# Summing the gathered expert rows of the last four chunks on TensorE

### What is the reference?

```python
def ffn(x):
    xt = x.reshape(-1, 128)
    shared = silu(xt @ sg_w.T) * (xt @ su_w.T) @ sd_w.T
    probs = sigmoid(xt @ router_w.T + routing_bias)
    topk_p, topk_idx = top_k(probs, 2)
    w = scatter(topk_idx, topk_p / sum(topk_p))
    h = silu(einsum('th,eih->tei', xt, wg)) * einsum('th,eih->tei', xt, wu)
    routed = einsum('te,teh->th', w, einsum('tei,ehi->teh', h, wd))
    return (shared + routed).reshape(x.shape)
...
x = layernorm(x + ffn(x))
```

### Which lines change?

Chunks 6, 4, 7 and 5 (`BY_PRODUCT`) are no longer added up by VectorE. Behind its last ordinary product TensorE opens one PSUM bank a chunk with the product of the identity and the chunk's `acc` (four times `open_sum`), and then closes each with the products of the identity and the two chosen rows (`close_sum`), accumulated in the bank. The statistics on VectorE and the normalisation on ScalarE read the bank instead of `acc`. Three of the four chunks stand one step later in the programs of VectorE and ScalarE.

```diff
-GATHERED_AT = {0: 34, 1: 36, 3: 38, 2: 40, 6: 45, 4: 46, 7: 47, 5: 49}
+GATHERED_AT = {0: 34, 1: 36, 3: 38, 2: 40, 6: 46, 4: 47, 7: 48, 5: 49}
...
+BY_PRODUCT = [f for f in GATHERED_AT if f not in FILLED and f not in IN_TIME]
...
+        def summed_in(f):
+
+            of = [ps_x[:], ps_r_bank[:], ps_gu[0][:, 0, :], ps_gu[0][:, 1, :]][BY_PRODUCT.index(f)]
+            return of if len(of.shape) == 3 else of[:, 0:CN].rearrange("p (t d) -> p t d", d=D)
+
+        def final(f, t):
+            return summed_in(f)[:, t, :] if f in BY_PRODUCT else acc[:, f * CT + t, :]
...
-                    act.activation(result[place % RESULTS][:, t, :], acc[:, f * CT + t, :], ACT.Identity, bias=shift[f][:, t:t + 1],
+                    act.activation(result[place % RESULTS][:, t, :], final(f, t), ACT.Identity, bias=shift[f][:, t:t + 1],
                                    scale=rstd[f][:, t:t + 1]).then_inc(f_result, 1)
...
-                    step(f"stats{t}", dve.bn_stats, stats[f][:, t, :], acc[:, f * CT + t, :])
+                    step(f"stats{t}", dve.bn_stats, stats[f][:, t, :], final(f, t))
...
             def combine(f, n):
                 step = end_step(f)
                 dve.wait_ge(chosen[f], 16)
-                if f not in IN_TIME and f not in FILLED:
-                    dve.wait_ge(y_out, SHARED_AT[2 * f + 1] + 1)
...
-                for f in [f for f, when in GATHERED_AT.items() if when == n]:
+                for f in [f for f, when in GATHERED_AT.items() if when == n and f not in BY_PRODUCT]:
                     combine(f, n)
                 for f in [f for f, when in END_AT.items() if when == n]:
+                    if f in BY_PRODUCT:
+                        dve.wait_ge(f_summed[f], 1)
...
+            def open_sum(f):
+
+                pe.wait_ge(y_out, SHARED_AT[2 * f + 1] + 1)
+                pe.wait_ge(rows_moved, PAIRS)
+                pe.wait_ge(p_dve[FINAL], picked(FINAL, "earlier"))
+                pe.wait_ge(hiddens, len(SEQUENCE))
+                pe.matmul(summed_in(f), ident[:], acc[:, chunk(f), :], start=True, stop=False)
+
+            def close_sum(f):
+
+                pe.wait_ge(chosen[f], 16)
+                pe.matmul(summed_in(f), ident[:], chosen_y[f][:, :, 0, :], start=False, stop=False)
+                pe.matmul(summed_in(f), ident[:], chosen_y[f][:, :, 1, :], start=False, stop=True).then_inc(f_summed[f], 1)
...
+            for f in BY_PRODUCT:
+                open_sum(f)
+            for f in BY_PRODUCT:
+                close_sum(f)
```

More of the change, by code:

```diff
@@ L1434, in expert_phase @@
                                   for t in range(2 * pair, 2 * pair + 2)] + ["var_eps", "shift"])
+    END_OF = [[name for name in END if f not in BY_PRODUCT or name not in ("first", "second")] for f in range(CHUNKS)]
     LATE_TILES = (CHUNKS - LATE) * CT
@@ L1472, in expert_phase @@
         ps_x = ps("ps_x", [P, CT, P])
-        ps_r = ps("ps_r", [P, 3, SHARE_TILES[FINAL], EXPERTS])
+        ps_r_bank = ps("ps_r", [P, BANK])
+        ps_r = ps_r_bank[:, 0:3 * SHARE_TILES[FINAL] * EXPERTS].rearrange("p (k t e) -> p k t e", k=3, e=EXPERTS)
         x_loaded, l_dve, l_powered, l_tokens, l_logits = (
@@ L1486, in expert_phase @@
         f_dve = [sem(f"f_dve{f}") for f in range(CHUNKS)]
+        f_summed = [sem(f"f_summed{f}") for f in range(CHUNKS)]
         f_rstd, f_result, out_stored = sem("f_rstd"), sem("f_result"), [sem(f"out_stored{p}") for p in range(RESULTS)]
@@ L1589, in power @@
             def power(f):
-                pool.wait_ge(f_dve[f], nth(END, "var_eps"))
+                pool.wait_ge(f_dve[f], nth(END_OF[f], "var_eps"))
                 pool.tensor_tensor(rstd[f][:], rstd[f][:], st["half"][:, 0:CT], ALU.pow).then_inc(f_rstd, 1)
@@ L1641, in normed @@
                 place = results.index(f)
-                act.wait_ge(f_dve[f], nth(END, "shift"))
+                act.wait_ge(f_dve[f], nth(END_OF[f], "shift"))
                 after(act, out_stored[place % RESULTS], 16 * (place // RESULTS))
                 for t in range(CT):
-                    act.activation(result[place % RESULTS][:, t, :], acc[:, f * CT + t, :], ACT.Identity, bias=shift[f][:, t:t + 1],
+                    act.activation(result[place % RESULTS][:, t, :], final(f, t), ACT.Identity, bias=shift[f][:, t:t + 1],
                                    scale=rstd[f][:, t:t + 1]).then_inc(f_result, 1)
@@ L1680, in end_step @@
             def end_step(f):
-                return Steps(dve, END, f_dve[f], lambda n: n)
+                return Steps(dve, END_OF[f], f_dve[f], lambda n: n)
             def end_pair(f, pair):
```

### What does the profiler show before the change?

One profiled execution on the slowest core, in us unless ns is written; L12 is line 12 of the kernel. 1 busy time (PEld: TensorE's weight loads), 2 busy tenths in 40 slices (PEclk: granted clock), 3 DMA queues, 4 the chain that ended last, 5 costly groups with the idle time before them and its releaser, 6 DMA issues. The chain is left out here.

```text
span 693.7 us, 12429 instructions
## 1 busy us (share of the span) xinstructions
PE 606.7 (87%) x3994; PEld 326.9 (47%) x3994; DVE 487.4 (70%) x1332; ACT 430.6 (62%) x597; POOL 375.9 (54%) x430
## 2 busy tenths in 40 slices
PE   2588999999999999999999979999979999999940
PEld 1233333244454245454343434457767777667840
DVE  3656787877887488977679796588746686336773
ACT  4676988777867976667875756644613644434433
POOL 3558555646345554433424677723773557777822
PEclk9999999999999999999999999999989999999985
DMA  9335205950000000000000011100032231435152
GB/s 259 151 126 188 65 1 160 312 161 2 0 7 1 1 18 4 16 5 17 16 1 6 17 32 39 45 16 4 10 97 53 79 83 58 117 105 183 57 182 61
DMA packets 56558, 47.76 MB, mean 69 GB/s; under 512 B 27392, under 2 KB 53664, under 8 KB 55840
## 3 DMA queue, kind: packets, MB, share of 16 engines
q1 hardware_dynamic: 45408, 35.63, 17.8%
q0 software_dynamic: 4352, 9.05, 3.8%
q10 hardware_dynamic: 6736, 2.30, 1.3%
HBM read 35.29 MB, written 28.98 MB: 93 GB/s over the span
## 5 line engine op out<-in xcount | busy, mean ns | idle before, releaser
L942 ACT ACTIVATE prob<-ps_s 128x1024 f32<-128x1024 f32 x320 | 308.4, 1024 | 103.2 <-PE ps_s L1300 70.5
L1342 PE MATMUL ps_v<-prob,va 128*32 128x512 f32 x1152 | 151.7, 609 | 1.5 <-POOL prob L830 1.3
L1300 PE MATMUL ps_s<-qs,ks 32*128 32x512 f16 x576 | 99.2, 390 | 21.9 <-ACT prob L942 13.9
L1585 POOL DMA_INDIRECT y_rows<-y,to_row x72 | 70.3, 976 | 39.9 <-DVE y L1706 21.9
L1300 PEld LDWEIGHTS ps_s<-qs,ks 32*128 32x128 f16 x576 | 24.5, 91 | 131.0 <-ACT prob L942 87.2
L830 POOL TENSOR_SCALAR_AFFINE_SELECT prob<-prob 128x1024 f32<-128x1024 f32 x64 | 68.8, 1094 | 22.9 <-ACT prob L942 22.7
L1091 DVE STREAM_TRANSPOSE sums<-ps_v 128x512 f32<-128x512 f32 x62 | 44.8, 723 | 47.8 <-PE ps_v L1336 27.1
L1618 ACT ACTIVATE gated<-ps_gu 128x512 f32<-128x512 f32 x46 | 27.5, 597 | 78.7 <-PE ps_gu L1813 62.4
L1813 PE MATMUL ps_gu<-weights,rows_t 128*128 x144 | 68.1, 595 | 0.0
L1336 PE MATMUL ps_v<-prob,vd 128*128 128x256 f32 (+1 forms) x292 | 60.2, 355 | 4.5 <-DVE marked L1112 3.8
L1336 PEld LDWEIGHTS ps_v<-prob,vd 128*128 128x128 f32 x292 | 50.0, 194 | 16.0 <-DVE prob L1119 7.6
(11 more groups left out here) (229 smaller groups left out, 1049.6 us busy)
## 6 DMA issues: line engine op xcount, KB each, us to landing
x_rows<-in_blank SPq DMA_DIRECT2D x8, 2112.0 KB, 12.6
rows<-x_rows SPq DMA_DIRECT2D x72, 66.0 KB, 2.0
chosen_y<-y_rows SPq DMA_DIRECT2D x8, 512.0 KB, 5.3
weights<-in_weights SPq DMA_DIRECT2D x1, 3456.0 KB, 13.7
vd<-v_rows SPq DMA_DIRECT2D x128, 4.0 KB
out<-result ACTq DMA_DIRECT2D x8, 256.0 KB, 2.2
marked<-in_hidden SPq DMA_DIRECT2D x3, 512.0 KB, 5.5
r_in<-in_hidden SPq DMA_DIRECT2D x6, 256.0 KB, 2.9
```

What stands on the lines that cost most here:

```text
L942: act.activation(probs_at(n, 0, SLOT_COLS), scores_at(n, 0, SLOT_COLS), ACT.Exp, scale=HD ** -0.5 / GAIN ** 2).then_inc(exped, 1)
L1300: last = pe.matmul(scores_at(n, j * BANK, BANK).rearrange("p (r q) -> p r q", r=REP), ks[b % QUERY_BATCHES][rows, kt * P:(kt + 1) * P], qs ...
L1342: last = pe.matmul(bank[g * VW:(g + 1) * VW, :, :], va[b % VALUE_BATCHES][:, kt, g, :], probs_at(n + g // 2, g % 2 * BANK, BANK).rearrange ...
L1585: pool.indirect_dma_start(y_rows, bass.IndirectOffsetOnAxis(ap=to_row[:, m, t:t + 1], axis=0), y[m][:, t, :], None).then_inc(y_sent[half_o ...
```

### How fast was the old version?

| | |
|---|---|
| device time of three executions | 695.70, 699.59, 701.11 us; median 699.59 us |
| span of the profiled execution | 693.7 us (its own device time was not recorded apart from the three) |
| TensorE busy over the span | 606.7 us, 87% |
| VectorE busy | 487.4 us, 70% |
| ScalarE busy | 430.6 us, 62% |
| GpSimd busy | 375.9 us, 54% |
| chain of waits: GpSimd's scatter of `y_rows` (line 1585) | 5% of the span |
| chain of waits: loads of `chosen_y` | 1% of the span |

### What did the forecast say?

VectorE was taken to bound the kernel after TensorE's last ordinary product: 673.1 + 4 x 2.4 = 682.7 us for the last rstd. ScalarE's two remaining chunks brought 686.6 against 686.74, so 699.4 us was predicted, range 696.0 to 702.0.

### Did it help?

The kernel needs nearly the same time, 0.47% less.

Over 12 executions each the changed kernel took 696.12 us (median; 694.75 to 700.30), the kernel before 699.78 us (695.70 to 702.28): ratio 0.9953, 95% interval 0.9932 to 0.9974. By the ratio that is 3.3 us or 0.47% faster, at least 1.8 us by the interval (the medians lie 3.7 us apart).

A forecast was written before the change was run, and what follows sets the result against it.

The forecast's parts named there:

- ScalarE must still do two chunks ... The gain is given back: At the end, chunk 7's shift stands behind chunk 5's statistics; ScalarE ends at 686.6 us against 686.74, so time stays.
- VectorE's 1.1 us: At the end on VectorE: the last rstd comes at 682.7 us, 1.1 us earlier than 683.77.
- The first of TensorE's four sums: Behind TensorE's last ordinary product: six products of 0.86 us make the first sum ready at 672.9 us, with handover 673.1.
- 4 x 2.4 us: VectorE's statistics of the last four chunks, about 2.4 us each, following the first sum without waiting for further sums.
- The products start 0.86 us apart: TensorE's 128x512 products at the end cost 0.86 us each at full clock, three products a chunk.
- The rival for slower: TensorE's clock falls to 0.50, the twelve products take 1.72 us each, time about 707 us; slower by over 1%: 0.06.
- the 5.7 us that VectorE's eight additions took: Additions taken off VectorE, 1.42 us a chunk over four chunks, not all of it on the path.

### Why was the prediction right in its range and wrong in a step?

The prediction gave 699.4 us (696.0 to 702.0) and no change beyond 1%; measured were 696.12 us and a ratio of 0.9953 (0.9932 to 0.9974). The time lies in the range, at its lower edge, and the change is smaller than 1%. But a gain of zero was argued, and there is one. That the time fell inside the range is luck: it did so by 0.12 us, and the range is nearly as wide as the spread of the kernel before over its twelve executions (695.70 to 702.28 us).

*The main cause.* The end of this kernel follows GpSimd's last instruction: in nine traces, of the two kernels and of variants of them, the span ended 8.76 to 8.84 us behind it. GpSimd's last work is the power of -1/2 of the last chunk, released by VectorE's statistics. With the additions moved to TensorE this power ended 15.62 us behind TensorE's last ordinary product in place of 17.54, and the span 24.46 us behind it in place of 26.33. That is 1.8 us, read from the traced execution of the change and a second traced one of the kernel before, in which the granted TensorE clock dipped alike ahead of the end (0.91 at 40 to 60 us, 0.83 at 420 to 440). VectorE began its first statistics later than in the first trace of the kernel before (5.19 us behind that product in place of 3.25), but went from there to its last rstd, the variance that the last power works on, in 9.34 us in place of 12.81. Which engine the end follows was tested on the changed kernel. A write of 1.38 us on GpSimd behind its last power moved GpSimd's end and the kernel's by 1.32 us; 1.64 us of writes on VectorE behind its last shift moved the kernel's end by nothing; taking two normalisations off ScalarE moved ScalarE's end by 0.66 us and the kernel's by 0.05, less than the 0.1 to which spans are read.

*The step that failed: "ScalarE must still do two chunks ... The gain is given back".* The prediction held that ScalarE, with two chunks left to normalise behind the last statistics, would end as late as before, and the kernel with it. The mechanism it named is there: the shift of chunk 7 stands behind chunk 5's statistics, and ScalarE's last chunk queues 0.51 us. What failed is that ScalarE's last end was taken for the kernel's. ScalarE ends 6.0 to 7.0 us ahead of the span's end (7.6 with GpSimd lengthened), and that distance changed from kernel to kernel, while GpSimd's did not: a sign that could have been had only from more than one trace. It was a sign alone, as VectorE's last shift kept its distance too (8.57 to 8.65 us ahead of the span's end in the six traces taken before VectorE was lengthened), until the writes told the two apart. ScalarE's end was also put too late, at 18.9 us behind TensorE's last product (686.6 - 667.7) where 18.17 was measured, 0.9 and 1.3 us sooner than in the two traces of the kernel before (19.03 and 19.42): not even on ScalarE was the gain given back.

*The step that was mis-sized: VectorE's 1.1 us.* The prediction had VectorE's last rstd come 1.1 us sooner. The first of TensorE's four sums was forecast 5.2 us behind TensorE's last product (672.9 - 667.7) and the statistics 5.4 behind; they started at 5.19. Four chunks of statistics were put at 4 x 2.4 us and took 9.34. So the last rstd came at 14.53 in place of the forecast 15.0, against 16.06 in the trace that the forecast rested on: 1.5 us. In that trace, moreover, the loads had been issued 3.53 us ahead of TensorE's last product; in the trace of the change and in the second one of the kernel before it was 3.0. The kernel before pays for such a delay: with the loads held back 1.7 us, and issued over 2.95 us in place of 2.01, its end came 2.8 us later, while the changed kernel with its loads held back 1.0 us kept its end at 24.42 us: the four opening products stand ahead of the first use of a load anyhow, and only the last closing pair waited, 0.82 us, for a sum that VectorE was not yet ready to take.

*What held.* The products start 0.86 us apart at a granted clock of 1.00 (2.4 GHz) from 670 to 680 us; TensorE went into them from its busy stretch and had no gap. The rival for slower, a granted clock of 0.50 (1.2 GHz) during the products, did not come. That some of the 5.7 us that VectorE's eight additions took would be lost to its wait for TensorE held as well: VectorE sat idle 4.73 us.

*How much is shown.* Of the 3.3 us that the ratio gives, 1.5 to 1.9 us are seen at the end. Order and products share them: with only the new step numbers GpSimd's end came at 16.76 us, 0.78 us sooner than in the second trace of the kernel before (0.39 than in the first), and the products bring 1.14 more; the first part rests on one trace, and its time (ratio 1.0012, 0.9996 to 1.0028) doesn't confirm it. The remaining 1.4 to 1.8 us were not found in any trace. Two pairs of executions, one of the kernel before and one with the change in each, met like dips: TensorE's last ordinary product ended at 669.47 and 669.54 us in the one, at 667.71 and 667.84 in the other (the change with VectorE lengthened), so nothing was gained ahead of the end, and the spans differed by 1.8 and 1.4 us. The runs also show that the rest needn't be the change's: an unchanged copy measured 1.0019 (1.0000 to 1.0039) against itself, and the kernel's executions differ by 6 us with the mean granted clock. The medians of the kernel before in its five groups of 10 or more executions were 697.39, 697.51, 697.71, 699.74 and 699.78 us, two of them, 697.71 and 699.74, on one chip in one run, and the change was measured against the highest; against the first three, taken in later runs, its 696.12 us would be a gain of 1.3 to 1.6 us. Four kernels with the same end stretch of 24.4 to 24.5 us (the change, and it with the loads held back, with VectorE lengthened and with ScalarE shortened) measured 0.9953, 0.9983, 0.9996 and 0.9973, on the mean 0.9976 or 1.7 us, which is what the end gives. That the clock's dips make up the whole rest is argued, not shown.

The Trainium skill ("Runtime: NRT & Kernel Launch", section "The ~15µs preamble/postamble breakdown") says that behind a kernel comes a barrier that waits for all engines, then resets of semaphores and DMA rings, some 5 us in all by its figures (1.5 + 1.5 + 2, an estimate). In these traces 8.8 us passed from GpSimd's last instruction to the end of the span, and GpSimd's was not the last to end: ScalarE's last normalisation ended 1.2 to 2.8 us behind it in every trace. The measurement decides. What fills the 8.8 us, and why GpSimd's end counts and not ScalarE's, shows in no trace and stays open.

### What carries over to other kernels?

Before a gain is called lost behind an engine, find out which engine's end the kernel's end follows: compare its distance to each engine's last instruction over several traces; an engine with a constant distance is a candidate (here GpSimd and VectorE both were), and a dummy write behind each candidate's last work tells which it is. A stage that waits for a load is shortened by filling the wait with work of an idle engine, here the four opening products, and the end then no longer moved when the loads came 1.0 us later. Where dips of the clock spread the times by 6 us, a change of 2 us is read from two traces with the same dips, counted from a common event; here the medians of one unchanged kernel lay 2.4 us apart.

### What did the hardware show?

The span ended 8.76 to 8.84 us behind GpSimd's last instruction in all nine traces, whether that was a power on 128x4 (eight traces) or a write of zeros (one), and regardless of ScalarE's last end (6.0 to 7.0 us ahead of the span's end, 7.6 with GpSimd lengthened).

Reading PSUM in place of SBUF made ScalarE's four normalisations of 128x128 shorter, 1.51 us in place of 1.65 (35 ns each), and left VectorE's statistics nearly as they were, 0.63 us for two in place of 0.61. The Trainium skill ("Perfetto Trace Analysis", section "Optimizing Scalar/DVE Operations") puts the overhead of an operation at about 93 ns from SBUF and 51 from PSUM on ScalarE: 42 ns less, near the 35 of the trace. For VectorE it has about 60 and 125 ns, 65 more from PSUM; the trace shows some 10 ns more for these statistics, and the measurement decides.
